# Turning the attention probabilities as two 16-bit pictures and joining them in ScalarE's copy

**Profile.** The page is one execution under the profiler, slowest core; times in us unless marked ns, Lnnn a source line. Parts: engine busy times, 40 slices in busy tenths (PEclk is TensorE's granted clock), DMA queues, the critical chain, the costliest instruction groups (busy, mean ns, idle before and its releaser), DMA issues. The chain is left out here.

```text
span 2229.8 us, 49188 instructions
## 1 busy us (share of the span) xinstructions
PE 2116.4 (95%) x14736; PEld 1846.0 (83%) x14736; DVE 1259.7 (56%) x3940; ACT 1150.0 (52%) x2754; POOL 709.8 (32%) x817
## 2 busy tenths in 40 slices
PE   5999998999994899999999999999999999997997
PEld 4888886888883789889888988988988988896775
DVE  5666665666652655555555555555555555553776
ACT  3433334333332566556656556666665655663443
POOL 0666663666665022211222112221222211211111
PEclk7999999999997899999999999999999999999998
DMA  5233334233335888888888888888888878850110
GB/s 181 81 113 113 113 103 156 81 113 113 113 103 178 287 271 265 252 267 273 256 263 270 256 263 277 257 254 273 266 258 263 274 254 263 275 168 25 48 46 35
DMA packets 310586, 430.34 MB, mean 193 GB/s; under 512 B 30785, under 2 KB 229313, under 8 KB 310530
## 3 DMA queue, kind: packets, MB, share of 16 engines
q1 hardware_dynamic: 273522, 295.41, 42.8%
q0 software_dynamic: 36864, 134.23, 17.8%
q10 hardware_dynamic: 144, 0.01, 0.0%
HBM read 374.87 MB, written 54.67 MB: 193 GB/s over the span
## 5 line engine op out<-in xcount | busy, mean ns | idle before, releaser
L1021 PE MATMUL scores<-k_seq,q_seq 128*128 128x288 f32 (+1 forms) x2048 | 562.8, 397 | 35.8 <-DMA k_seq<-in_k_turned 32.1
L1050 PE MATMUL outs<-probs_t,v_seq 128*128 128x128 f32 x4096 | 543.5, 276 | 0.0
L965 ACT ACTIVATE probs_t<-cached_t 128x512 f32<-128x512 f32 x512 | 305.6, 597 | 410.7 <-PE cached_t L1031 410.6
L1050 PEld LDWEIGHTS outs<-probs_t,v_seq 128*128 128x128 f32 x4096 | 497.4, 192 | 1.3
L1021 PEld LDWEIGHTS scores<-k_seq,q_seq 128*128 128x128 f32 x2048 | 351.9, 192 | 97.6 <-DMA k_seq<-in_k_turned 32.3
L923 DVE RECIPROCAL inverse<-total 128x1 f32<-128x1 f32 x512 | 83.8, 164 | 575.8 <-PE scores L1021 575.2
L957 ACT ACTIVATE probs<-scored,top 128x544 f32<-128x544 f32 x512 | 380.3, 743 | 32.1 <-DVE top L917 31.8
L917 DVE CUSTOM_DVE_ANT_0 scored<-scores,mask_rows 128x544 f32<-128x544 f32 x512 | 361.0, 705 | 23.5 <-PE scores L1021 23.5
L1031 PE MATMUL cached_t<-ident,probs 128*128 128x128 f32 x2048 | 308.6, 273 | 0.0
L889 POOL COPY rows_now<-value_rows 128x4 uint32 (+1 forms) x64 | 12.0, 187 | 925.2 <-PE outs L1050 496.1
L1031 PEld LDWEIGHTS cached_t<-ident,probs 128*128 128x128 f32 x2048 | 255.2, 141 | 52.9 <-issue 2.8
(11 more groups left out here) (178 smaller groups left out, 2369.8 us busy)
## 6 DMA issues: line engine op xcount, KB each, us to landing
k_seq<-in_k_turned SPq DMA_DIRECT2D x1024, 128.0 KB
q_kept<-q_out SPq DMA_DIRECT2D x32, 1024.0 KB, 4.3
q_seq<-q_kept SPq DMA_DIRECT2D x64, 512.0 KB
mask_rows<-mask_rows_kept SPq DMA_DIRECT2D x64, 272.0 KB
w_rows<-in_Wq SPq DMA_DIRECT2D x32, 256.0 KB, 4.3
x_rows<-in_x SPq DMA_DIRECT2D x32, 256.0 KB, 2.9
wo_rows<-in_Wo SPq DMA_DIRECT2D x32, 256.0 KB, 3.1
k_kept<-k_out SPq DMA_DIRECT2D x32, 256.0 KB, 4.7
```

The source lines that it names most:

```text
L965: nc.scalar.activation(probs_t[:, unit % 2, 0:CH, :], cached_t[:, :, :], ACT.Copy).then_inc(cached_kept, 1)
L1021: ins = nc.tensor.matmul(scores[:, low:high].rearrange("p (j t) -> p j t", t=PSIZE), q_seq[:, par, h, :], k_seq[:, par, first:last, h, :], ...
L1050: ins = nc.tensor.matmul(outs[:, i, quad * P:(quad + 1) * P], v_seq[:, par, c, h * D:(h + 1) * D], probs_t[:, unit % 2, c, :], start=(c == ...
```

**Old kernel.**

| | before |
|---|---|
| time, median of 2 runs | 2232.07 us (2231.11 to 2233.02) |
| time of the profiled execution | 2231.58 us |
| its span | 2229.8 us |
| PE busy (whole span) | 2116.4 us, 95% |
| ACT busy (whole span) | 1150.0 us, 52% |
| DVE busy (whole span) | 1259.7 us, 56% |
| 1100 to 1500 us: PE, ACT, DVE busy | 398.27, 243.56, 215.86 us |
| granted TensorE clock from 1100 to 1500 us | 1.00 |

**Task.**

```
scores = einsum('bqhd,bkhd->bhqk', q, k_all) * SCALE      # 512 cached keys + 32 new ones
scores = where(valid, scores, -1e30)
probs  = softmax(scores, axis=-1)
o      = einsum('bhqk,bkhd->bqhd', probs, v_all)
x      = x + (o @ Wo.T) @ w_ternary
```

**Patch.** The tile `cached_t` becomes 16-bit, with two 128-wide pictures for each of its four chunks: the first holds the even halves of each 32-bit word, the second the odd halves. Each chunk is turned by two transposes of 16-bit elements taken at a step of two, with a 16-bit identity that ScalarE makes once. ScalarE's copy reads both pictures as whole numbers of 16 bits and writes them alternately, so that `probs_t` holds the same 32-bit words as before. The PSUM size of `cached_t` in bytes stays the same, and so do the scores, the product with the values and the transposes of `new_probs`.

```diff
+U16 = mybir.dt.uint16
...
-        cached_t = ps("cached_t", [P, CH, P])
+        cached_t = ps("cached_t", [P, CH, 2, P], BF16)
+        ident16 = sb("ident16", [P, P], BF16)
...
+        ident16_made = sem("a_ident16_made")
...
         @block.scalar
         def _(act):
+            nc.scalar.activation(ident16[:, :], ident[:, :], ACT.Copy).then_inc(ident16_made, 1)
...
-                nc.scalar.activation(probs_t[:, unit % 2, 0:CH, :], cached_t[:, :, :], ACT.Copy).then_inc(cached_kept, 1)
+                nc.scalar.activation(probs_t[:, unit % 2, 0:CH, :].bitcast(U16).rearrange("p c (q h) -> p c q h", h=2), cached_t[:, :, :, :].bitcast(U16).rearrange("p c h q -> p c q h"), ACT.Copy).then_inc(cached_kept, 1)
...
                 wait(pe, cached_kept, n)
+                if isinstance(tile, int) and tile * UNITS + unit == 0:
+                    pe.wait_ge(ident16_made, 1)
                 for c in range(CH):
-                    ins = nc.tensor.transpose(cached_t[:, c, :], probs[:, s, c * P:(c + 1) * P], ident[:, :])
+                    words = probs[:, s, c * P:(c + 1) * P].bitcast(BF16).rearrange("p (k h) -> p k h", h=2)
+                    for half in range(2):
+                        ins = nc.tensor.transpose(cached_t[:, c, half, :], words[:, :, half], ident16[:, :])
                 ins.then_inc(cached_turned, 1)
```

**Forecast.** The prediction took TensorE to bound the attention stage and summed 2232 us before, 25 us for the turns and 3 us for ScalarE's longer copy to 2260 us, range 2234 to 2350.

**Effect.** Slower: a run takes 2.2% more time than it did.

| | before | after |
|---|---|---|
| time, median | 2232.07 us (2231.11 to 2233.02) | 2280.97 us (2280.46 to 2281.47) |
| ratio after/before, 95% interval | | 1.0218 (1.0202 to 1.0235) |
| span of the profiled execution | 2229.8 us | 2278.6 us |
| PE busy | 2116.4 us | 2151.4 us |
| ACT busy | 1150.0 us | 1365.0 us |

The account below looks back on a forecast made before the run.

Parts of the forecast that it names:

- TensorE sets the pace in attention, and its step is almost without a gap: Attention stage: TensorE's step repeats every 2.25 us almost without a gap; ScalarE sits idle 0.96 or 0.32 us before its copy.
- Nothing can be gained: Turns on TensorE: eight 16-bit turns at 0.055 us take 0.44 us, like four 32-bit ones; faster by over 2%: chance 0.03.
- The turns cost 25 us, the middle between 0.055 and 0.067 us each: Turns on TensorE: between no loss and 0.10 us more a step, 51 us over 512 steps; 25 us taken.
- ScalarE's copy grows by 0.43 us: ScalarE's copy of turned probabilities: 512 to 1024 elements at 0.85 ns each, to about 1.03 us, 0.43 us longer.
- That costs 3 us, at most 14: Longer ScalarE copy: 0.11 us over the idle time in four `heads` steps of sixteen, 128 times; 14 us at most, 3 counted.
- the lag of three steps: Attention stage: the three-step lag was to absorb part of the 0.11 us by which ScalarE's copy exceeds its idle time.
- The likeliest class, within 2%: Whole kernel: time within 2% of before, chance 0.57, against 0.40 for slower by over 2% and 0.03 for faster.
- a rival that did not come: Turns on TensorE: 16-bit weight loads do not hide, up to 225 us more, about 2457 us; half gives 2345; no separate chance.

**Why the prediction was right or wrong.**

The kernel slowed from 2232.07 to 2280.97 us because of two costs, neither of them in the turns themselves. First, ScalarE's copy of the turned probabilities grew from 597 to 1023 ns and pushed back its next work, the copy of finished `outs` to `heads`, that frees a bank of `outs`; TensorE waited for it, about 27 us. Second, the 32-bit weight load of the value product no longer hides behind the short 16-bit turn ahead of it, about 17 us. The turns added 4 us, and the transposes of the new keys' probabilities behind them 1 us. With the copy alone made long, on 32-bit turns, the kernel took 2263.5 us (31.7 more than before); with the 16-bit turns and a short copy 2253.4 us (21.6 more). The two add up to 53 us where both together cost 49, since a longer step of TensorE gives ScalarE more time: the first of the waits is 0.36 us with 32-bit turns and 0.30 us with 16-bit ones. The scores that stand ahead of turns, which neither cost touches, took 432.3 us from the 27th of the 512 steps on, before and after.

- *TensorE sets the pace in attention, and its step is almost without a gap.* Right for most steps: a step was 2.25 us, and what was added to it was added to the time. Two of the steps that copy `heads` were already held up a little by ScalarE, as told below.
- *Nothing can be gained.* Right: eight 16-bit turns take 0.45 us, four 32-bit ones 0.44. A 16-bit turn of 128 columns took half a 32-bit one, 0.056 us, with its weight load. The Trainium skill, "TensorE: Matmul & The Clock Gate", section "Back-to-back issue gap", gives about 81 ns for each matmul in a stream of weight loads and matmuls of 128 columns, and about 56 ns for the gap of matmuls by themselves. The trace shows the second though each turn has its load; by the first, an estimate, the eight turns would have taken 0.65 us.
- *The turns cost 25 us, the middle between 0.055 and 0.067 us each.* The size of TensorE's part (22 us) was near by luck, and the place was wrong. The turns cost 4 us, 0.01 us a step; 0.067 us each, taken from matmuls of 512 columns, was too much. The value product behind them cost 17 us: 0.94 in place of 0.89 us in the three steps of four in which it stands right behind a 16-bit turn. On the kernel with the short copy, putting one 32-bit turn last brought it back to 0.89 us and the kernel to 2236.8 us; the same instructions with the 32-bit turn first took 2253.3 us. The prediction had named weight loads only as a danger to the 16-bit turns, whose loads hid fully; it was the 32-bit load behind them that did not.
- *ScalarE's copy grows by 0.43 us.* Right: 1023 - 597 = 426 ns, 0.83 ns an element. The Trainium skill, "ScalarE: Activation LUTs", section "Step-by-step: what each stage is for", states 0.833 ns an element for fp32 and bf16 alike; the trace agrees, here with whole numbers of 16 bits.
- *That costs 3 us, at most 14.* This is the step that failed: 27 us. It set the longer copy against ScalarE's idle time (0.96 us, and 0.32 us in the steps that copy `heads`) and let the lag of three steps absorb what was over. But idle time says whether ScalarE keeps up, not when its last result is wanted. In the kernel before, the copy of `heads` stood last in ScalarE's step and ended at 1503.30 us, and the value product into that bank began at 1503.42, with no lag behind it. Not even these 0.12 us were to spare, because the weight load starts 0.11 us ahead of the matmul where nothing holds it up. Here it started at 1503.35, 0.05 us behind the copy and 0.07 us ahead of the matmul, and that value product took 0.93 us and that of the fourth bank, in every second pair of sequences, 0.98 us, in place of 0.89. Pushed back 0.43 us, the copy held up TensorE by 0.30 us in every pair of sequences, by 0.40 us at the fourth bank in every second pair, and before the folded projection by 0.42 us each time. With the long copy on 32-bit turns, the two steps grew by 0.42 and 0.43 us, all of the lengthening. Adding up TensorE's timeline, against the kernel with 16-bit turns and a short copy: 15.0 us before value products, 1.8 us of weight loads laid open by those waits, 6.4 us before the projection, and 3.7 us in the first 26 and the last few steps. With the copies of `heads` for three of the four banks put ahead of the exponential in the changed kernel, the waits before value products vanished and the time fell to 2273.4 us, though the late exponential made new waits before the scores.
- *Sum 2260 us, range 2234 to 2350.* 21 us under the time, and inside the range, whose upper end covered half of a rival that did not come (the weight loads of the 16-bit turns laid open). TensorE's term was 25 us against 22, ScalarE's 3 against 27. The likeliest class, within 2%, did not come: the ratio is 1.0218.

The lines of the kernel before behind the 1503.30, 1503.35 and 1503.42 us: ScalarE's copy, TensorE's weight loads, and its matmuls in the steps of the second and the fourth bank.

```profile
1502.66 0.64 ACT L999 ACTIVATE heads<-outs 128x256 f32<-128x256 f32 x2
...
1503.35 0.97 PEld L1050 LDWEIGHTS outs<-probs_t,v_seq 128*128 128x128 f32 x8
...
1502.98 0.60 PE L1031 MATMUL cached_t<-ident,probs 128*128 128x128 f32 x4
1503.42 1.09 PE L1050 MATMUL outs<-probs_t,v_seq 128*128 128x128 f32 x8
1504.35 1.08 PE L1021 MATMUL scores<-k_seq,q_seq 128*128 128x288 f32 x4
...
1507.63 0.60 PE L1031 MATMUL cached_t<-ident,probs 128*128 128x128 f32 x4
1508.07 1.15 PE L1050 MATMUL outs<-probs_t,v_seq 128*128 128x128 f32 x8
1509.05 1.08 PE L1021 MATMUL scores<-k_seq,q_seq 128*128 128x288 f32 x4
```

**What to carry to other kernels.**

On an engine with time to spare, look for the result that another engine wants soonest after it is made, and measure that gap from the end of the producer to the start of its user, counting the user's weight load as its start; a longer instruction ahead of that result is paid for beyond the gap, whatever the idle time of the engine. Halving the elements' width and doubling the instructions left the turns on TensorE where they were (0.45 against 0.44 us), and a short matmul covered less of the long weight load that followed: where short and long kinds are mixed, try a long one last before the value product's kind of load.

**What the runs showed of the hardware.**

Where a matmul of 0.11 us, one of 0.056 us or none ran ahead, the same 32-bit value product took 0.89, 0.94 and 0.99 us. The durations of PEld do not show it: the value product's loads have a mean of 192 ns before and after, and only the start of the first load against that of the first matmul moves, from 0.11 us ahead to 0.05 or 0.06 us, and to none behind a wait. Nor do PE's busy figures (the mean of a value matmul goes from 276 to 281 ns). A 32-bit turn, whose load is recorded at 0.14 us, lost only about 0.01 us behind a 16-bit one; what sets the two kinds of load apart, no run here shows. A 16-bit PSUM picture read by ScalarE in alternating order took the same 1023 ns as the same number of 16-bit elements in plain order (1024 ns, in the kernel with 32-bit turns), so the weaving cost nothing here and only the number of elements was paid for.
